# An eight-core Macaron layer: two-bank projections and early table products ahead of the attention loop

### Which function is being tuned?

```python
def _layernorm(x): ...
def ffn(x, controller, f1, bias, f2):       # called twice, same weights
    grouped = x.reshape(B, L // 32, 32, d)
    logits = einsum('bgtd,des->bgtes', grouped, controller) + tie
    perm = (logits == max over t)
    dispatched = einsum('bgtd,bgtes->bgesd', grouped, perm)
    inner = relu(einsum('bgesd,desf->bgesf', dispatched, f1) + bias)
    intermediate = einsum('bgesf,esfd->bgesd', inner, f2)
    return einsum('bgesd,bgtes->bgtd', intermediate, perm)   # the combine

def attn(x, Wq, bq, Wk, bk, Wv, bv, Wo, bo, rel_table):
    Q, K, V = proj(x, Wq, bq), proj(x, Wk, bk), proj(x, Wv, bv)  # 16 heads of 64
    rel_pos = clip(i - j + 1023, 0, 2046)
    scores = (Q K^T + Q . rel_table[rel_pos]) / 8
    return softmax(scores) V Wo^T + bo

x = x + 0.5 * ffn(_layernorm(x))
x = x + attn(_layernorm(x))
x = x + 0.5 * ffn(_layernorm(x))
# x is (8, 2048, 1024) float32: one sequence of 2048 rows on each core
```

### Which lines change?

The projections ahead of the loop take two PSUM banks (3584 and 3072) in turn, each with its own token; in the loop they take 3584 alone, as before. The table products of blocks 0 and 1 are put into the list of pieces after the first 12, take one of the three rotating pairs of banks, and four pieces are emitted a tile instead of three. The table (gttd, 128 x 2047) is loaded before the combine instead of after it. The residual tiles move from the staging area of the table products to 4096, XA + 14336 and XA + 15360. ScalarE and VectorE wait for the last three xs1 stores before the last pieces; GpSimd waits for the last combine matmul. The read-backs of blocks 0 and 1 follow the last projection piece in the order of the program.

```diff
@@ -557,7 +557,7 @@
                              ap(XT[t % NX], [[1, 1024]]), SSEM[t % NX])
                 if per_tile is not None:
                     used[t] = per_tile(t, XT[t % NX], y)
-            return [s_t[t] for t in range(NT - NX, NT)]
+            return [s_t[t] for t in range(NT - NX, NT)], c_t[NT - 1]
 
         def emit_attn(ffn, in_hbm, src_hbm, dst_hbm):
             NEG = -3.0e38
@@ -597,40 +597,47 @@
                 scr(BQS, BQS + 8), scr(BQ, BQ + 8), 0.125, None, ALU.mult))
             wt("scalar", bq_tok)
             h_tok = {}
-            state = {"pj": None, "q": [None] * 4, "k": [None, None],
+
+            pj = {"banks": [BK_PJ, BK_PV], "i": 0, BK_PJ: None, BK_PV: None}
+            state = {"q": [None] * 4, "k": [None, None],
                      "v": [None, None], "wk": w_k, "wv": w_v, "wq": w_q}
 
             def proj_qk_piece(p, dst, woff, bof, scale, wtok, nb, part):
                 if part == 0:
-                    wt("tensor", wtok, state["pj"], h_tok[4 * nb + 2],
+                    pj["i"] += 1
+                bank = pj["banks"][pj["i"] % len(pj["banks"])]
+                if part == 0:
+                    wt("tensor", wtok, pj[bank], h_tok[4 * nb + 2],
                        h_tok[4 * nb + 3])
                 tok = None
                 for m in (2 * part, 2 * part + 1):
-                    tok = mm(PS[:, BK_PJ:BK_PJ + 512],
+                    tok = mm(PS[:, bank:bank + 512],
                              ap(woff + 128 * m, [[1, 128]]),
                              ap(HBASE + 2048 * m + 512 * nb, [[1, 512]]),
                              m == 0, m == 7, sig=(m == 7))
                 if part < 3:
                     return None
                 wt("scalar", tok)
-                state["pj"] = do("scalar", lambda e: e.activation(
-                    ap(dst + 512 * nb, [[1, 512]]), PS[:, BK_PJ:BK_PJ + 512],
+                pj[bank] = state["pj"] = do("scalar", lambda e: e.activation(
+                    ap(dst + 512 * nb, [[1, 512]]), PS[:, bank:bank + 512],
                     AF.Identity, bias=scr(bof + p, bof + p + 1), scale=scale))
                 return tok
 
             def proj_v_piece(p, c):
-                wt("tensor", state["wv"] if c == 0 else None, state["pj"],
+                pj["i"] += 1
+                bank = pj["banks"][pj["i"] % len(pj["banks"])]
+                wt("tensor", state["wv"] if c == 0 else None, pj[bank],
                    h_tok[c])
                 tok = None
                 for m in range(8):
-                    tok = mm(PS[:, BK_PJ:BK_PJ + 128],
+                    tok = mm(PS[:, bank:bank + 128],
                              ap(HBASE + 2048 * m + 128 * c, [[1, 128]]),
                              ap(WV + 128 * m, [[1, 128]]),
                              m == 0, m == 7, sig=(m == 7))
                 wt("vector", tok)
-                state["pj"] = do("vector", lambda e: e.tensor_tensor(
+                pj[bank] = state["pj"] = do("vector", lambda e: e.tensor_tensor(
                     ap(VT[p % 2] + 128 * c, [[1, 128]]),
-                    PS[:, BK_PJ:BK_PJ + 128],
+                    PS[:, bank:bank + 128],
                     ap(BVR + 128 * p, [[1, 128]]), ALU.add))
                 return tok
 
@@ -701,16 +708,19 @@
             t_done = {}
             QSSEM = ("qwa", "qwb", "qwc")
 
-            def emit_qr(n, ci):
+            def emit_qr(n, ci, ahead=False):
                 p, q = n // 16, n % 16
                 ch = qr_chunks(q)
                 if ci >= len(ch):
                     return lambda: None
                 o, wd, g, special = ch[ci]
-                wt("tensor", state["q"][q // 4], qr_free[0], gt_ld)
+                pair = next_pair() if ahead else BK_Q // 1024
+                bank = 1024 * pair
+                wt("tensor", state["q"][q // 4], gt_ld,
+                   pair_free[pair] if ahead else qr_free[0])
                 tok = None
                 for h in range(2):
-                    tok = mm(pap(BK_Q + 512 * h, [[1, wd]]),
+                    tok = mm(pap(bank + 512 * h, [[1, wd]]),
                              ap(QT + 128 * q, [[1, 128]], 64 * h, 64),
                              ap(GT + g, [[1, wd]], 64 * h, 64),
                              True, True, sig=(h == 1))
@@ -723,15 +733,17 @@
                     wt("scalar", tok, qs_free[slot])
                     ev = do("scalar", lambda e: e.activation(
                         ap(base, [[640, 2], [1, wd]]),
-                        pap(BK_Q, [[512, 2], [1, wd]]), AF.Copy, scale=1.0))
+                        pap(bank, [[512, 2], [1, wd]]), AF.Copy, scale=1.0))
                     if special:
                         col = 0 if fill_first else wd - 1
                         fo = QS[slot] if fill_first else QS[slot] + wd
                         ev = do("scalar", lambda e: e.activation(
                             ap(fo, [[640, 2], [1, 128]]),
-                            pap(BK_Q + col, [[512, 2], [0, 128]]),
+                            pap(bank + col, [[512, 2], [0, 128]]),
                             AF.Copy, scale=1.0))
                     qr_free[0] = ev
+                    if ahead:
+                        pair_free[pair] = ev
                     od, wdd = o, wd
                     if special:
                         wdd = wd + 128
@@ -966,34 +978,37 @@
                     nb = t // 4
                     todo.extend(pk[4 * nb:4 * nb + 4] + pq[4 * nb:4 * nb + 4]
                                 + pv[4 * nb:4 * nb + 4])
+                if t == 3:
+                    todo.extend(lambda n=n, ci=ci: emit_qr(n, ci, True)()
+                                for n in (0, 1) for ci in range(4))
 
             def per_tile(t, src, y):
                 if t >= 1:
                     emit_h_tr(t - 1)
                 hx_t[t] = emit_ln_tile(t, src, HX[t % 2], y,
                                        (tr_t.get(t - 2),))
-                for _ in range(3):
+                for _ in range(4):
                     if todo:
                         todo.pop(0)()
                 return (hx_t[t],)
 
-            stores = emit_combine(ffn, in_hbm, src_hbm, SR,
-                                  [TAIL + 8192 + 1024 * i for i in range(3)],
-                                  per_tile)
+            gt_ld = dma("sync", ap(GT, [[1, 2047]]), gttd[:, :], "ld")
+            stores, read = emit_combine(
+                ffn, in_hbm, src_hbm, SR, [4096, XA + 14336, XA + 15360],
+                per_tile)
+            wt("gpsimd", read)
             emit_h_tr(NT - 1)
-            wt("sync", ("pe", b.cnt["pe"]))
-            gt_ld = dma("sync", ap(GT, [[1, 2047]]), gttd[:, :], "ld")
+            wt("scalar", *stores)
+            wt("vector", *stores)
             for piece in todo:
                 piece()
 
 
+            emit_rd(0)
+            emit_rd(1)
             qr_free[0], c_free[0], t_free[0] = pair_free
-            wt("scalar", *stores)
-            wt("gpsimd", ("pe", b.cnt["pe"]), ("ve", b.cnt["ve"]))
-            for n in (0, 1):
-                for ci in range(4):
-                    emit_qr(n, ci)()
-                emit_rd(n)
+            pv_free[0] = pj[BK_PV]
+            pj["banks"] = [BK_PJ]
 
             queue = []
             for n in range(NIT):
```

### What did one profiled run look like?

One profiled execution on the slowest core, in us unless ns is written; L12 is line 12 of the kernel. 1 busy time (PEld: TensorE's weight loads), 2 busy tenths in 40 slices (PEclk: granted clock), 3 DMA queues, 4 the chain that ended last, 5 costly groups with the idle time before them and its releaser, 6 DMA issues.

```text
span 4047.7 us, 80426 instructions; the slowest of 8 cores (3984.1 to 4047.7 us)
## 1 busy us (share of the span) xinstructions
PE 3510.5 (87%) x29600; PEld 2208.5 (55%) x29600; DVE 2089.4 (52%) x2643; ACT 1554.1 (38%) x1985; POOL 190.2 (5%) x293
## 2 busy tenths in 40 slices
PE   6987487999999999999999999999988499688842
PEld 4766144565575565566566566556555344377610
DVE  4333232666666666666666666666677311433311
ACT  3222122544544554554554454454455200222200
POOL 0000000000000000000000000000000000000001
PEclk8799688999999999999999999999999799779965
DMA  4567863664564564564465465455476322435697
GB/s 132 167 204 249 284 236 130 202 196 155 185 214 143 187 208 150 173 213 158 166 212 178 160 208 183 153 202 178 148 216 215 129 97 73 152 125 209 206 327 257
DMA packets 247231, 746.71 MB, mean 184 GB/s; under 512 B 16336, under 2 KB 66000, under 8 KB 237648
## 3 DMA queue, kind: packets, MB, share of 16 engines
q1 hardware_dynamic: 182864, 422.79, 30.8%
q0 software_dynamic: 64000, 318.79, 23.6%
HBM read 414.49 MB, written 327.02 MB: 183 GB/s over the span
## 4 chain that ended last, share of the span: by engine, by line
PE 75%; DMA 11%; ACT 4%; issue 4%; DVE 4%; SPq 1%; DVEq 0%; POOL 0%; ACTq 0%; POOLq 0%
PE PS L158 65%; PE PS L155 10%; DMA out<-SCR 3%; DMA SCR<-f2r 3%; ACT SCR L901 3%; DMA itb<-SCR 1%; DMA SCR<-x 1%; ACT SCR L839 1%; DVE SCR L808 1%; DVE SCR L898 1%; DMA SCR<-aofm 1%; SPq L56 1%; DMA SCR<-itb 1%; DMA xs<-SCR 1%; DMA SCR<-xs 1%
## 5 line engine op out<-in xcount | busy, mean ns | idle before, releaser
L158 PE MATMUL PS<-SCR 128*64 128x128 f32 (+5 forms) x20864 | 3166.3, 393 | 345.5 <-DMA SCR<-itb 85.0
L158 PEld LDWEIGHTS PS<-SCR 128*64 128x64 f32 (+2 forms) x20864 | 1784.1, 167 | 1260.3 <-issue 1207.4
L808 DVE TENSOR_TENSOR SCR<-PS,SCR 128x1024 f32<-128x1024 f32 (+3 forms) x608 | 642.2, 1056 | 759.0 <-PE PS L158 725.2
L155 PEld LDWEIGHTS PS<-IDENT,SCR 64*128 64x128 f32 (+1 forms) x8736 | 458.0, 140 | 555.2 <-issue 533.1
L155 PE MATMUL PS<-IDENT,SCR 64*128 64x64 f32 (+1 forms) x8736 | 556.3, 235 | 169.7 <-DVE SCR L287 61.8
L818 DVE TENSOR_REDUCE SCR<-SCR 128x2 f32<-128x1024 f32 x512 | 622.5, 1216 | 26.7
L839 ACT ACTIVATE SCR<-SCR 128x2048 f32<-128x2048 f32 x256 | 510.6, 1996 | 123.1 <-DVE SCR L832 122.7
L724 ACT ACTIVATE SCR<-PS 128x1024 f32<-128x1024 f32 (+2 forms) x448 | 414.1, 924 | 248.1 <-PE PS L158 236.8
L901 ACT ACTIVATE SCR<-PS 128x1024 f32<-128x1024 f32 x256 | 262.4, 1025 | 364.0 <-PE PS L155 349.0
L898 DVE COPY SCR<-PS 128x1024 f32<-128x1024 f32 x256 | 311.2, 1216 | 24.7 <-PE PS L155 23.6
L863 ACT ACTIVATE SCR<-PS 128x128 f32<-128x128 f32 x128 | 35.5, 278 | 528.3 <-PE PS L155 528.3
(11 more groups left out here) (47 smaller groups left out, 602.3 us busy)
## 6 DMA issues: line engine op xcount, KB each, us to landing
qsl<-SCR SPq DMA_DIRECT2D x320, 512.0 KB, 4.6
itb<-SCR POOLq DMA_DIRECT2D x64, 1024.0 KB, 12.6
SCR<-itb SPq DMA_DIRECT2D x32, 2048.0 KB, 20.5
SCR<-f1p SPq DMA_DIRECT2D x64, 512.0 KB, 9.4
SCR<-f2r SPq DMA_DIRECT2D x64, 512.0 KB, 12.7
SCR<-qsl POOLq DMA_DIRECT2D x16, 2048.0 KB, 10.7
SCR<-qsl POOLq DMA_DIRECT2D x16, 1920.0 KB, 10.6
SCR<-qsl POOLq DMA_DIRECT2D x16, 1792.0 KB, 9.2
```

The source lines that it names most:

```text
L155: return do("tensor", lambda e: e.matmul(out, lhsT, rhs, start=start, stop=stop, is_transpose=True), sig)
L158: return do("tensor", lambda e: e.matmul(out, lhsT, rhs, start=start, stop=stop), sig)
L808: e.tensor_tensor(sr(n, a0, [[1, w]]), pap(BK_C + a0 - j0, [[512, 2], [1, w]]), in1, ALU.add))
```

### How long did it take before?

| | before |
|---|---|
| time, median of 3 runs (lowest to highest), us | 4029.34 (4026.16 to 4219.11) |
| profiled execution: own time / span of its slowest core, us | 4049.32 / 4047.7 |
| TensorE / VectorE / ScalarE busy, share of the span | 87% / 52% / 38% |
| mean granted clock, slowest core, as a share of full speed | 0.933 |
| TensorE busy 500 to 520, 600 to 620, 640 to 660, 660 to 680 us | 16.11, 15.45, 13.09, 16.10 us of 20 |
| bytes moved 500 to 520, 600 to 620, 640 to 660, 660 to 680 us | 282, 53, 117, 211 GB/s |

### What was expected?

TensorE was taken to bound the loop, transfers and TensorE together the combine. Savings of 16 + 4.5 + 18 less 7, 5 and 4 make 22 us, plus 2 for the clock: 4029 less 24 is 4005 us, 8 in 10 between 3986 and 4023.

### Did it help?

The kernel needs nearly the same time, 0.49% less.

The kernel became 0.5% faster: the ratio of the times, after over before, is 0.9951, with a 95% interval of 0.9931 to 0.9970. On the 4029.34 us of before that is 4009.6 us, or 20 us less (12 to 28). The median of all 20 runs of after is 4015.55 us, of 20 runs of before 4055.59 us; both hold runs in which one die was granted a lower clock and took longer, which the ratio leaves out, and where the profile of an experiment is of such a run, its stages are given for cores 0 to 3, on the die that kept its clock. The forecast was 24 us less. The total is close; the terms behind it are not.

The account below looks back on a forecast made before the run.

Parts of the forecast that it names:

- 18 from the second bank: Inside the combine: a second bank removes TensorE's waits for projection evictions, counted as 18 us saved.
- 7 for TensorE's work on the products: In the combine: six table products with their hand-overs add 6 to 8 us of TensorE, 7 in the sum.
- 4 for transfers: In the combine: about 3.8 MB moves in, about 14 us if transfers bound it throughout; charged 4 us in the sum.
- the gap behind the last projection closes: Between last V piece and first scores: of 17.8 us only about 2 us of content matmuls stay, 16 us saved.
- 4.5 us for the second bank behind the last transposition: Behind the last transposition: about 4.5 us of eviction waits removed, whole, since nothing else can bind there.
- four projection pieces a tile: End of the combine: tile 15 is left without pieces, so its normalization is exposed, costing about 5 us.
- the early table costs about 4 us: Ahead of the first itb load: the table's load stands before it, costing about 4 us.
- The case named against the forecast: Whole combine bound by transfers: 3.8 MB cost 14 us, second bank gives nothing there, time near 4035 us; no chance given.
- 2 us for a better clock at the loop's start: At the loop's start: starting without gaps should keep the clock up and give 2 us more.

### Why the total was nearly right and its terms were not

**The main cause of the outcome.** Ahead of the loop the change took 25.8 us out of the stretch between the last residual add and the first scores (the tail, 60.7 to 34.9 us), and lost 12.4 us in the combine (167.9 to 180.3) and 4.6 us before it. Of 25.8 us, 8.8 are left. The loss in the combine comes from the table products being made in its middle: their 2.7 MB of stores went into a stretch where the DMA engines then showed a share of 1.01 to 1.06. With the same products at the end of the combine, where the share had been 0.23, the combine took 162.1 us and not 180.3, and the kernel stood at 0.9882 of the time before, against 0.9914 for the change beside it. The intervals of the two ratios (0.9797 to 0.9968 and 0.9878 to 0.9949) overlap: the stage times show the difference, and the whole times only point the same way.

**The total came out near by luck.** Ahead of the loop 22 us had been forecast and 8.8 came. The combine and the stretch before it were to be 7 us shorter (18 from the second bank, less 7 for TensorE's work on the products and 4 for transfers) and became 17 longer; the tail gave 10 us more than forecast. The other 10 of the 18.9 us by which the mean span fell lie outside the stage, where the forecast had only 2.

**Right: the gap behind the last projection closes.** The forecast took 16 us from the products, the store and the read-back between the last V piece and the first scores. It was 17.8 us on core 0 (18.6 us of gap before, 0.85 after) and 17 in the mean. The 4.5 us for the second bank behind the last transposition came to 3.8 us on core 0 (28.0 to 24.2 us from the start of its eviction to the end of the last V piece's).

**Wrong in sign: four projection pieces a tile.** The forecast charged 5 us, since tile 15 has no pieces left to cover its normalization. The exposure is real, but the pieces that used to stand between the last residual add and the last transposition were now done earlier. On core 0 that stretch went from 15.4 to 7.3 us (608.73 to 624.09, and 596.68 to 603.98): 8.1 us gained. It was 7.3 us with one bank too, so it isn't the second bank; no run went back to three pieces. Together these three make the tail of core 0 shorter by 29.6 us, where 15.5 had been forecast. The mean is 25.8: cores 0 to 3 gained 28.8 us and cores 4 to 7 23.0, at a lower granted clock (0.75 from 632 to 669 us on core 4, 0.89 from 597 to 629 us on core 0).

**The step that failed: 18 us from the second bank inside the combine, and 4 us for transfers.** The forecast took the sum of TensorE's waits for evictions as time that the bank would give back. It charged transfers with 4 us in the sum, which the early load of the table uses up by itself (below), so that the products' 2.7 MB of stores were priced at nothing, though it named 14 us for the case that transfers bind. Both steps rest on TensorE ending last in the combine. It doesn't in tiles 8 to 12: on core 0 its waits for evictions fell from 32.4 to 12.5 us, and its waits for a normalized tile rose from 8.6 to 20.4. Tiles 4 to 8 did get faster, 47.5 to 37.3 us, but tiles 8 to 12 went from 45.5 to 65.2 us, behind x loads that wait for xs1 stores. With one bank the combine took 183.4 us and not 180.3, so the second bank was worth 3 us there, and 5 in the tail. Nor are the 18 us there without the crowding: with the products late, two banks and four pieces, the combine was 5.8 us shorter than before. With the products behind the projections again the combine took 164.4 us against 180.2 (cores 0 to 3); with their stores cut to a sixteenth of the bytes, 170.0 against 180.3; with the stores on ScalarE's queue, 176.3 against 180.2 (cores 0 to 3). So about 10 of the 18 us that the products' place costs are the bytes (7 on one die, 14 on the other; 12.5 us by the DMA engines' own time), and 3 to 4 us the order on the queue of the itb loads, the loads of the feed-forward intermediate, whose next one stood behind stores that waited for their evictions. What remains was not measured apart, and these parts need not add up. TensorE's own work for the products is in it, and so are its waits for their evictions, 6.8 us in two places from 480 to 555 us on core 0. Two of these evictions waited themselves, 2.5 and 2.8 us, for an earlier store of the products to land.

**Right: the early table costs about 4 us.** The table is loaded ahead of the first itb load. The time up to the first residual add rose from 32.2 to 36.8 us, and it lay between 36.5 and 37.5 us in the six further runs, which all load the table early. It was not tried later.

**The case named against the forecast** (transfers bind the combine, the second bank gives nothing there, residual loads stand behind late stores, 4035 us) was the right mechanism. It didn't turn the sign, since the tail gave 10 us more than forecast.

**Not there: 2 us for a better clock at the loop's start.** The maximum of the fourth block was done 74.0 us behind the first scores before, and 77.0 after. The trace hints why: TensorE's granted clock was 0.61 and 0.65 on core 4 from 560 to 600 us and still 0.76 from 680 to 700 us. On cores 0 to 3, at 1.00 from 680 to 700 us, the figure was 73.5 us, against 74.2 on the same cores before. The loop as a whole was 4.3 us shorter and the part behind it 3.7. On single cores that part took 836 to 872 us before and 835 to 856 after; no run looked into it, and it is open whether these 8 us belong to the change. With the 8.8 us ahead of the loop and 2.0 us ahead of the stage they make up the 18.9 us by which the mean span fell.

A page of the Trainium skill, "HBM Reference", section "Specifications (TRN2)", gives each core of a pair about 358 GB/s when both stream. The traces agree roughly, as all eight cores run: windows of 20 us of the combine with a DMA share of 0.98 or more moved 245 to 373 GB/s in five of these executions, 333 in the middle. So the GB/s alone don't say how near to their limit the transfers are. A share near 1 in one window doesn't say either that the stage is late: with the products late, core 0 showed 1.00 and 335 GB/s from 520 to 540 us, and its residual loads still went out 10 to 16 us apart.

### What carries over to other kernels?

Before you move work out of a gap into an earlier stage, look at what that stage is short of in its own windows, transfers as much as engines, and at which part of it: here the same six products cost about 18 us in the middle of the combine and nothing that could be measured at its end. A sum of waits on the busiest engine is no forecast of what removing them gives, where buffers come free by a store that has to land; the engine gets ahead for a few tiles, and then waits for the loads. A store put on the queue of the prefetches also holds them until its own producer is done, and a load that waits for one store holds the next store behind it.

### What was not expected of the hardware?

A store of 512 KB took 7.2 to 9.2 us to land beside moderate traffic and 19.1 to 19.6 us when loads of 2 MB and the products' stores were in flight, more than twice as long. The products' stores are not needed for it: in the kernel before, at the start of the combine on core 0 with a DMA share of 1.00 from 440 to 460 us, a store of the same size took 20.0 us (chain: start us, us, what):
```profile
450.69 20.04 DMA xs<-SCR
471.33 8.81 DMA SCR<-x
```
As the stores of the tiles go out one at a time, such a landing sets the pace of the tiles. The Trainium skill says on its page "DMA: Bandwidth & Descriptors", section "Queues, rings and completion order", that a transfer's completion mark lands only after every earlier write of that DMA engine, across its queues. The 19 us agree with it, but no run here tells it from plain sharing of the engines.
